# Scan layers: a ring of three u tiles, one scratch bank, block-diagonal output weights and softplus per channel group

## The diff under test

The eight PSUM banks are dealt out anew: u gets a ring of three windows (six banks) in place of two, y keeps one, and one scratch bank takes the place of two and of the bank that held the transposed B, which is now a fill of scratch as well ("bt"). B's diagonals have two buffers, so that they are all made within two windows. The slots are set by window (0 to 23), in another order, and the sums over states lag by two steps where they lagged by one. Softplus, the finishing of delta and its wait are done for each channel group. The output product takes both halves of the positions in one 128-row product with block-diagonal weights, nine of them in place of twelve of 64 rows, and the residual and the output are kept in 128 rows of (half, 64 channels), loaded and stored by six transfers each. xn has one buffer in place of two. On SyncE's queue the output is stored before the next delta is copied, and the copies wait for their own group.

```diff
-S_STEPS, S_RING = 12, 3
+S_STEPS, S_RING, U_RING = 12, 3, 3
+S_WINDOWS = 2 * S_STEPS
...
-        "a1": ["norm"], "a2": ["tail.0", "tail.1"],
-        "a3": ["de.0"], "b3": ["de.1"], "a4": ["de.2"], "b4": ["tail.2", "tail.3"],
-        "a5": ["bc"], "a6": ["x.0"], "b6": ["x.1"], "a7": ["x.2"],
-        "b7": ["dx.0", "dx.1"], "b8": ["dx.2"],
+        3: ["norm"], 4: ["tail.0"], 5: ["tail.1"], 7: ["tail.2"], 9: ["de.0"], 10: ["de.1"], 11: ["de.2"],
+        13: ["bc"], 14: ["bt"], 17: ["x.0"], 19: ["dx.0", "x.1"], 21: ["dx.1", "x.2"], 23: ["dx.2"],
...
-FIRST_FILLS = ["norm", "de.0", "de.1", "de.2", "bc", "x.0", "x.1", "x.2", "dx.0", "dx.1", "dx.2"]
+FIRST_FILLS = ["norm", "de.0", "de.1", "de.2", "bc", "bt", "x.0", "dx.0", "x.1", "dx.1", "x.2", "dx.2"]
 MAIN_FILLS = flat(fill_order(False, False))
+TAILS = 3
...
-        x_res = sb("x_res", [C, 2, L])
-        o_sb = sb("o_sb", [C, 2, L])
-        xn = sb("xn", [C + 1, 2, 2, 2, HALF])
+        x_res = sb("x_res", [128, 3, HALF])
+        o_sb = sb("o_sb", [128, 3, HALF])
+        xn = sb("xn", [C + 1, 2, 2, HALF])
...
-        b_diag = sb("b_diag", [128, 4, 8, 2, 64])
+        b_diag = sb("b_diag", [128, 2, 4, 8, 2, 64])
...
-        w_out = sb("w_out", [128, 3, 192])
+        w_out = sb("w_out", [128, 3, 3, 128])
...
-        u_ps = ps("u_ps", [128, 4, HALF])
+        u_ps = ps("u_ps", [128, U_RING, 2, HALF])
         y_ps = ps("y_ps", [128, HALF])
-        b_ps = ps("b_ps", [128, HALF])
-        scratch = ps("scratch", [128, 2, HALF])
+        scratch = ps("scratch", [128, HALF])
...
+        def res_rows(t, g):
+
+            return t.rearrange("(q c) h w -> c q (h w)", c=64).rearrange("c q (a g z) -> g c q a z", a=4, g=2)[g]
...
-                    sp.dma_start(x_res[:, :, :], src[n.count(1, 0)]).then_inc(res_loaded, 16)
+                    for g in range(2):
+                        for q in range(3):
+                            sp.dma_start(x_res[64 * g:64 * g + 64, q, :].rearrange("p (a z) -> p a z", a=4),
+                                         res_rows(x_src[n.count(1, 0)], g)[:, q]).then_inc(res_loaded, 16)
                 def store(n):
-                    sp.wait_ge(res_added, n.count(2, 2))
-                    sp.dma_start(dst[n.count(1, 0)], x_res[:, :, :]).then_inc(out_stored, 16)
+                    sp.wait_ge(res_added, n.count(3, 3))
+                    for g in range(2):
+                        for q in range(3):
+                            sp.dma_start(res_rows(x_dst[n.count(1, 0)], g)[:, q],
+                                         x_res[64 * g:64 * g + 64, q, :].rearrange("p (a z) -> p a z", a=4)).then_inc(out_stored, 16)
...
-                def fill_u(n, s, win):
-
+                def fill_u(n, w):
+
+                    s, win = divmod(w, 2)
                     db, npq = divmod(s, 4)
                     if npq == 0 and win == 0:
                         await_drained(pe, fill(n, f"dx.{db}"))
-                    if db == 0 and win == 0:
-                        pe.wait_ge(diag_made, n.count(4, npq + 1))
-                    if not (n.first and s == 0):
-                        pe.wait_ge(scanned, n.count(SCANS, 4 * s - 2 + 2 * win))
+                    if w == 0:
+                        await_drained(pe, fill(n, "bt"))
+                    if not (n.first and w < U_RING):
+                        pe.wait_ge(scanned, n.count(SCANS, 2 * (w - U_RING) + 2))
                         pe.sem_inc(window_free, 1)
...
-                def project_out(n, co):
-
-                    fs = [fill(n, f"tail.{2 * co + g}") for g in range(2)]
-                    for f in fs:
-                        await_bank(f)
-                    pe.wait_ge(y_kept, n.count(3, 3))
+                def project_out(n, q):
+
+                    if q == 0:
+                        pe.wait_ge(y_kept, n.count(3, 3))
                     for db in range(3):
-                        for g in range(2):
-                            rows = slice(64 * g, 64 * g + 64)
-                            last = nc.tensor.matmul(scratch[0:C, fs[g].bank, :], w_out[rows, db, co * C:(co + 1) * C],
-                                                    y_sb[rows, n.s, db, :], start=(db == 0), stop=(db == 2))
-                            if db == 2:
-                                last.then_inc(filled, 1)
+                        last = nc.tensor.matmul(scratch[:, :], w_out[:, db, q, :], y_sb[:, n.s, db, :],
+                                                start=(db == 0), stop=(db == 2))
+                    last.then_inc(filled, 1)
...
-                    fill_u(n, 0, 0)
-                    fill_u(n, 0, 1)
+                    fill_u(n, 0)
+                    fill_u(n, 1)
                 def main(n):
-                    for s in range(S_STEPS):
-                        of, next_s = (n, s + 1) if s < S_STEPS - 1 else (after(n), 0)
-                        on = not (is_last(n) and s == S_STEPS - 1)
-                        if on:
-                            fill_u(of, next_s, 0)
-                        make_slot(n, f"a{s}")
-                        if on:
-                            fill_u(of, next_s, 1)
-                        if s:
-                            sum_states(n, s - 1)
-                        elif not n.first:
-                            sum_states(before(n), S_STEPS - 1)
-                        make_slot(n, f"b{s}")
-                        if s == 7 and not is_last(n):
-                            turn_b(after(n))
+                    for w in range(S_WINDOWS):
+                        if w + 2 < S_WINDOWS:
+                            fill_u(n, w + 2)
+                        elif not is_last(n):
+                            fill_u(after(n), w + 2 - S_WINDOWS)
+                        if w % 2 == 0:
+                            if w >= 4:
+                                sum_states(n, w // 2 - 2)
+                            elif not n.first:
+                                sum_states(before(n), w // 2 + S_STEPS - 2)
+                        make_slot(n, w)
...
-                def soft_log(n):
-                    k = n.count(2, 0)
-                    for db in (1, 2):
-                        await_drained(act, fill(n, f"de.{db}"))
-                    nc.scalar.activation(delta[:, :, :], delta[:, :, :], ACT.Exp, scale=-1.0).then_inc(soft_step, 1)
+                    nc.scalar.activation(in_order(delta[:, db, :]), by_lane(scratch[:, :]), ACT.Abs)
+                    nc.scalar.activation(in_order(relu[:, db, :]), by_lane(scratch[:, :]), ACT.Relu).then_inc(drained, 1)
+                    await_drained(act, f)
+                    nc.scalar.activation(delta[:, db, :], delta[:, db, :], ACT.Exp, scale=-1.0).then_inc(soft_step, 1)
                     act.wait_ge(soft_step, k + 1)
-                    nc.scalar.activation(delta[:, :, :], delta[:, :, :], ACT.Ln, bias=1.0).then_inc(soft_step, 1)
+                    nc.scalar.activation(delta[:, db, :], delta[:, db, :], ACT.Ln, bias=1.0).then_inc(soft_step, 1)
...
-                        if s == 3 and not last:
-                            normalise(after(n))
-                        if s:
-                            take_slot(n, f"b{s - 1}")
                         if s == 1 and not last:
                             square_mean(after(n))
-                        take_slot(n, f"a{s}")
-                        if s == 6 and not last:
-                            soft_log(after(n))
+                        take_slot(n, 2 * s)
+                        if s == 2 and not last:
+                            normalise(after(n))
+                        take_slot(n, 2 * s + 1)
...
-                    for s in range(S_STEPS):
-                        scan(n, s, 0, 0)
-                        scan(n, s, 0, 1)
-                        if s == 0:
-                            diagonals(n, 3)
+                    for w in range(S_WINDOWS):
+                        s, win = divmod(w, 2)
+                        scan(n, s, win, 0)
+                        scan(n, s, win, 1)
+                        if w == 3 and not n.first:
+                            keep_y(before(n), 2)
+                        if w in (11, 19):
+                            keep_y(n, w // 8 - 1)
                         if not last:
-                            if s == 0:
-                                channel_stats(after(n), 0)
-                            if s == 1:
+                            if w < 2:
+                                channel_stats(after(n), w)
+                            if w == 2:
                                 channel_moments(after(n))
-                            if s == 7:
-                                make_dx(after(n), 0)
-                            if s >= 9:
-                                diagonals(after(n), s - 9)
-                        scan(n, s, 1, 0)
-                        scan(n, s, 1, 1)
-                        if s == 1 and not n.first:
-                            keep_y(before(n), 2)
```

(127 more changed lines are left out.)

98 lines of the change are left out of this document (48 added, 50 removed).

## What the kernel has to compute

```python
B, C, H, W = x.shape; L = H * W                        # 16, 192, 32, 32; L = 1024
seq = x.reshape(B, C, L).transpose(0, 2, 1)
proj = seq @ W_proj.T + b_proj
x_in, delta = proj[..., :DIM], proj[..., DIM:2 * DIM]  # DIM = 192
Bm = proj[..., 2 * DIM:2 * DIM + D_STATE]              # D_STATE = 16
Cm = proj[..., 2 * DIM + D_STATE:]
A = -jnp.exp(A_log)
delta = jax.nn.softplus(delta + dt_bias)
def step(h, inp):
    d_t, x_t, b_t, c_t = inp
    h = jnp.exp(d_t[..., None] * A) * h + (d_t * x_t)[..., None] * b_t[:, None, :]
    return (h, jnp.einsum('bdn,bn->bd', h, c_t))
y = scan(step) + x_in * D
out = y @ W_out.T + b_out
```

## Baseline

| | |
|---|---|
| median of 3 runs | 4935.69 us |
| the profiled execution's own time | 4898.84 us |
| its span | 4896.9 us |
| TensorE, matmuls busy | 4124.4 us (84%) |
| TensorE, weight loads busy | 2495.8 us (51%) |
| VectorE busy | 3215.0 us (66%) |
| ScalarE busy | 2037.8 us (42%) |
| GpSimd busy | 2298.9 us (47%) |
| mean granted TensorE clock | 0.874 of full speed |

### Its profile

One profiled execution on the slowest core, in us unless ns is written; L12 is line 12 of the kernel. 1 busy time (PEld: TensorE's weight loads), 2 busy tenths in 40 slices (PEclk: granted clock), 3 DMA queues, 4 the chain that ended last, 5 costly groups with the idle time before them and its releaser, 6 DMA issues. The chain is left out here.

```text
span 4896.9 us, 164294 instructions
## 1 busy us (share of the span) xinstructions
PE 4124.4 (84%) x72176; PEld 2495.8 (51%) x72176; DVE 3215.0 (66%) x3591; ACT 2037.8 (42%) x2549; POOL 2298.9 (47%) x685
## 2 busy tenths in 40 slices
PE   5985898989999758888889888875888888888887
PEld 5984666666666534444444444443444444444444
DVE  6545666667576447766676676664776676667667
ACT  2322444343434334444444444433444444444443
POOL 1112121111212027666666666673666666666667
PEclk9997999999999868888888888886888888888888
DMA  9524242323233134333433343233333343334323
GB/s 101 75 52 116 61 119 68 112 75 105 88 93 97 31 89 95 91 76 91 99 78 76 93 105 76 67 79 83 93 93 76 85 105 80 76 86 114 76 64 82
DMA packets 280074, 418.55 MB, mean 85 GB/s; under 512 B 26636, under 2 KB 181008, under 8 KB 279364
## 3 DMA queue, kind: packets, MB, share of 16 engines
q1 hardware_dynamic: 279400, 408.23, 35.5%
HBM read 266.66 MB, written 91.16 MB: 73 GB/s over the span
## 5 line engine op out<-in xcount | busy, mean ns | idle before, releaser
L1131 POOL TENSOR_TENSOR l_h<-l_h,l_c_rep 128x2048 f32<-128x2048 f32 x384 | 1736.4, 4526 | 748.4 <-DVE l_h L1034 748.2
L742 PEld LDWEIGHTS l_u_ps<-l_b_diag,l_dx_t 32*64 32x64 f32 x49152 | 889.0, 147 | 790.0 <-issue 787.4
L742 PE MATMUL l_u_ps<-l_b_diag,l_dx_t 32*64 32x64 f32 x49152 | 995.1, 236 | 259.8 <-issue 143.1
L1034 DVE TENSOR_TENSOR_SCAN l_h<-l_decay,l_u_ps 128x512 f32<-128x512 f32 x768 | 893.3, 1205 | 445.0 <-PE l_u_ps L742 353.8
L1034 DVE TENSOR_TENSOR_SCAN l_h<-l_decay,l_h,l_u_ps 128x512 f32<-128x512 f32 x768 | 937.4, 1262 | 233.5 <-PE l_u_ps L742 233.2
L884 ACT ACTIVATE l_decay<-l_delta_rep,l_a_neg 128x1024 f32<-128x1024 f32 x768 | 851.8, 1143 | 491.3 <-DVE l_h L1034 487.7
L755 PE MATMUL l_y_ps<-l_h,l_state_sum 128*64 128x512 f32 x3072 | 969.1, 758 | 27.1 <-issue 20.9
L1640 ACT ACTIVATE l_probs<-l_work 128x532 f32<-128x532 f32 (+1 forms) x384 | 217.3, 566 | 560.6 <-PE l_work L1494 553.9
L755 PEld LDWEIGHTS l_y_ps<-l_h,l_state_sum 128*64 128x64 f32 x3072 | 225.4, 164 | 377.9 <-issue 335.2
L1809 DVE RECIPROCAL l_den<-l_den 96x1024 f32<-96x1024 f32 x32 | 209.6, 6549 | 196.6 <-ACT l_den L1653 196.6
L1525 PE MATMUL l_acc<-l_probs,l_v 128*32 128x176 f32 (+3 forms) x3072 | 292.9, 275 | 24.5 <-ACT l_probs L1640 20.1
(11 more groups left out here) (160 smaller groups left out, 5510.1 us busy)
## 6 DMA issues: line engine op xcount, KB each, us to landing
l_c_rep<-l_c_by_state SPq DMA_DIRECT2D x256, 512.0 KB, 6.8
l_delta_rep<-l_delta SPq DMA_DIRECT2D x384, 128.0 KB, 2.5
l_x<-x_after_l SPq DMA_DIRECT2D x48, 768.0 KB, 5.3
l_x_res<-x_after_l SPq DMA_DIRECT2D x48, 768.0 KB, 5.4
l_qk_parts<-l_qk SPq DMA_DIRECT2D x48, 768.0 KB, 4.8
x_after_l<-l_x_res SPq DMA_DIRECT2D x32, 768.0 KB, 4.4
l_x<-x SPq DMA_DIRECT2D x64, 192.0 KB, 8.9
x_after_l<-l_x SPq DMA_DIRECT2D x64, 192.0 KB, 4.1
```

What stands on the lines that cost most here:

```text
L742: made = nc.tensor.matmul(u_ps[64 * par:64 * par + 64, r, at:at + 64], dx_t[rows, n.s, db, k, 64 * g:64 * g + 64], b_diag[rows, npq, c, pa ...
L1034: nc.vector.tensor_tensor_scan(h[:, s % S_RING, npi, t], decay[:, 2 * (s % 2) + npi, t], u, start, ALU.mult, ALU.add).then_inc(scanned, 1)
L1131: nc.gpsimd.tensor_tensor(view, view, c_rep[:, 2 * q:2 * q + 2, :], ALU.mult).then_inc(c_applied, 1)
```

## Expected

TensorE was taken as the limit, by waiting and by half clock after waits. Savings of 12.6 us a batch less added costs gave 6.4 us, times 32 about 205 us: 4,730 us, between 4,580 and 4,900 us.

## On the chip

Faster: a run takes 3.5% less time than it did.

The changed kernel takes 4750.82 us, the median of four runs (4747.71 to 4771.73), against 4927.52 us for the kernel before, timed beside it. The ratio is 0.9647 with a 95% interval of 0.96 to 0.9694: faster by 177 us. The forecast was 4,730 us.

A forecast was written before the change was run, and what follows sets the result against it.

The forecast's parts named there:

- The waits and the half clock behind them: Scan layers: TensorE's waits for dx (2.4 us a batch) and xn (2.2) end, with another 6 us of half clock.
- The third u window: Scan layers: a third u tile takes half of TensorE's 3.7 us wait for scans, saving 2 us a batch.
- The wider output product: Scan layers: nine full-width output products at 0.94 us replace six row-paired ones, adding 2.9 us a batch.
- The single scratch bank: Scan layers: TensorE waits for the draining engine where two fills touch, adding about 3.3 us a batch.
- The sum: Both scan layers: a net gain of 6.4 us a batch, times 32 about 205 us.
- The fear of a slower kernel: Fills wait for ScalarE's drains, half clock spreads, a batch grows 3 us: 5,030 us; chance of slower 0.12.
- The gaps of issue: TensorE's gaps of issue while C is loaded were to stay; no size given.

## Looking back

### Why the prediction was right, and where its terms were not

The changed kernel is 177 us faster, 4750.82 us against 4927.52. The main cause is that two results are ready when TensorE needs them: dx, since the softplus of delta comes earlier (in the change for each channel group, with dx itself made two steps or more later), and the normalised input xn. Both were the end of a chain on other engines that TensorE waited for once a batch, 2.4 us for dx and 2.2 us for xn. Moving just the normalisation and the one softplus a step earlier in the kernel before, with nothing else of the change but a wait that keeps delta's buffer safe, took 4574.14 us against 4941.59; putting both back late in the changed kernel raised it from 4750.82 to 5145.24 us. So these two steps are worth more than the whole gain, and the rest of the change gives about half of it back.

What such a wait costs can be read in the kernel before, around one wait for dx. TensorE's work in order (start us, us):

```profile
2302.96 1.94 PE L755 MATMUL l_y_ps<-l_h,l_state_sum 128*64 128x512 f32 x8
2304.72 1.89 PE L772 MATMUL l_scratch<-l_xn,l_w_x 97*64 97x512 f32 x8
2306.54 1.16 PE L742 MATMUL l_u_ps<-l_b_diag,l_dx_t 32*64 32x64 f32 x64
2309.96 3.37 PE L772 MATMUL l_scratch<-l_xn,l_w_x 97*64 97x512 f32 x8 [2.25 <-DVE l_dx L1058]
2313.26 1.98 PE L742 MATMUL l_u_ps<-l_b_diag,l_dx_t 32*64 32x64 f32 x64
2315.17 3.68 PE L755 MATMUL l_y_ps<-l_h,l_state_sum 128*64 128x512 f32 x8
```

The same three pieces take 1.89, 1.16 and 1.94 us ahead of the wait and 3.37, 1.98 and 3.68 us behind it. The wait of 2.25 us costs 4 us more in slow work.

- **The waits and the half clock behind them.** The prediction took 4.6 us of waits and 6 us of half clock a batch, 10.6 us or 339 us in all. Measured by the two early steps alone: 367 us, 11.5 us a batch. The step held, a little short, with waits a little smaller and half clock larger than forecast: by the traces of the two kernels from 2,000 to 3,000 us TensorE's idle time fell by 4.0 us a batch (12.6 to 8.6) and its busy time for the same work by 7.7 (84.2 to 76.5). In the kernel before, the granted clock had read 0.50 in the 8 us behind such a wait, and it read 1.00 in the busy stretch ahead. The mean clock of the stretch from 2,000 to 3,000 us rose from 0.83 to 0.90 with the two early steps alone, and to 0.91 in the changed kernel. The Trainium skill, "TensorE: Matmul & The Clock Gate", Part 1, says that the gate passes either half or all of the pulses, by how busy the array is; this trace agrees, with 0.50 behind the wait and 1.00 in a stretch that was busy throughout.
- **The third u window, the term that was mis-sized.** The prediction gave it 2 us a batch, half of TensorE's wait for scans, as though the rest of the order stayed. That wait rose instead, from 38.7 to 69.3 us in 1,000 us, and taking the third window away cost 455 us, 14.2 us a batch. The step forgot that the same change makes the kernel need it. With early delta and xn but only two windows, the new order took 5206.02 us, where the old order with early steps and two windows took 4574.14: all else in the change (the new slots, the later sums, the single scratch bank, the wider product, the smaller transfers) costs 632 us together, and the third window buys 455 of them back. What is left, 177 us as timed, is why the change brings 177 us and not 367. In the new order the window and the early steps are each needed: without either it is slower than the kernel before (5206.02 and 5145.24 us). What a third window would bring in the old order, whose eight banks are all in use, was not tested.
- **The wider output product.** Forecast 2.9 us a batch more. Over the whole trace these products keep TensorE busy 276.8 us in 32 batches, 8.65 us each, against 180.4 us, 5.64 each, before: 3.0 us more. Leaving out three of the nine products gave 64 us of time as timed (51 us by the ratios to the kernel before), 1.6 to 2.0 us a batch. The term held as work on TensorE and was somewhat large as time. It is about a third of the 177 us given away.
- **The single scratch bank.** Forecast 3.3 us of TensorE's waits for its draining. The wait for dx_t, the one such wait that shows, is 15.1 us in 11.4 batches, 1.3 us: as a direct wait the term was too large by 2 us. The prediction had nothing for VectorE's waits: those for the sums (81.3 us in 1,000 us), for ScalarE's y_sb (41.0) and for the transposed B (40.0) are new, while its wait for u fell from 205.5 to 14.3 us. What the single bank costs in all was not tested alone.
- **The sum.** Forecast 6.4 us a batch, measured 177 / 32 = 5.5. The early steps were foreseen in mechanism and size, 339 us against 367. For all the rest together the forecast was 134 us of loss (64 us gained by the window, 198 lost by the product and the bank); measured are 177 us, as 632 lost and 455 regained. That these two totals are near is luck, since neither of the large terms was seen.
- **The fear of a slower kernel**, that each fill waits for its draining and the half clock spreads, did not come about: the clock rose. Without the third window the changed kernel was slower than the kernel before, 5206.02 us, but by TensorE's waits for scans (147.4 us in 1,000 us) and not by the clock, which was 0.84 there against 0.83 before.
- **The gaps of issue** were to stay as they were. From 2,000 to 3,000 us they fell from 41.6 to 20.0 us; from 3,400 to 4,400 us, in the second scan layer, they rose from 51.0 to 74.3 us.

What stays open is the rest of the 177 us. Summing earlier in the new order doesn't bring it back: the two kernels that did took 4841.93 and 4802.17 us. Holding back two loads of C gave 26 us, with intervals that overlap. The traces show where the time lies, against the old order with the early steps. Between the starts of two normalisations the first batch of each scan layer takes 65.3 us against 50.8, which is 29 us more in all. In the second scan layer the five batches that span the back edge of the loop take 98 to 102 us against 86 to 89, 63 us more in all, while their neighbours take 85 to 86 us against 84 to 85. (The loop body is two batches, so each engine jumps back once in two.) The gaps on TensorE in that layer are put down to issue; from 3,400 to 4,400 us, in the changed kernel and then in the old order with the early steps:

```profile
PE l_u_ps L748 <- issue: 60.5, 17, 6.7
...
PE l_scratch L768 <- issue: 13.8, 5, 3.2
```

```profile
PE l_u_ps L745 <- issue: 30.1, 19, 3.6
```

The Trainium skill, "Runtime: NRT & Kernel Launch", Instruction fetch mechanics, says that a taken branch whose target lies outside the pages of instructions at hand makes the engine wait for a fetch. No run here isolates that, nor the smaller transfers of the residual and the output: the changed kernel moves 371,301 DMA packets where the kernel before moved 280,074.

### What to carry to other kernels

Ask first which result TensorE waits for once in each round, and whether its producer could start a step earlier in its own order: two such moves, with one wait to keep a buffer safe, gave 367 us here, twice what the whole rebuilt schedule gave. Price a wait on TensorE with the stretch at half clock that follows it; here one of 2.2 us cost 5.8 (4.0 to 6.6 by the interval). And when a change both reorders a pipeline and deepens its ring, measure each alone: here the deeper ring only paid for a part of what the new order cost.

### What the runs showed that was not expected

- A ring of three u windows was worth 455 us in the new order, while the old order with two reached 4574.14 us, the fastest of all complete kernels here.
- Summing over the states one step earlier took away a wait of VectorE (104.4 us in 1,250 us for the sums) and made the kernel slower by 91 us (69 by the ratios): the same engine then waited 193.7 us for the decays in place of 61.6, and TensorE 22.1 us for GpSimd.
- Work taken off TensorE came back only in part: a third of the output product, 2.8 us a batch at 0.94 us a product, gave 1.6 to 2.0 us.
